# Diagonal blocks of the adjacency that carry the multiple of x in the neighbour sums

## The diff under test

`AD` holds the four 128x128 diagonal blocks of the turned adjacency, loaded by a DMA of its own. GpSimd adds the diagonal matrix to them (`DSUM`). ScalarE writes the rounded sum over the diagonal blocks in `ADJT`; VectorE takes the rest of the rounding into `DLO`, which lies in `XT_HI`'s buffer. The eight matmuls with `ADJT` so hold the multiple of x as well, and the rest is multiplied by `XH` in four rounded matmuls. This is made anew for each layer and graph, and before the last layer ScalarE puts the plain blocks back. Left out below are the import, the lines that name the semaphores, and unchanged code.

```diff
@@ -114,6 +115,11 @@
     return SETS - 1 if i == STREAM - 1 else p if (p := set_at(i, 18)) != SETS - 1 else None
 
 
+def diagonal_blocks(t, row):
+
+    return AP(tensor=t.tensor, offset=t.offset, ap=[row, [t.shape[-1] + P, NB], [1, P]])
+
+
 class Signal:
 
 
...
@@ -230,6 +236,10 @@
         DSC = two("dsc", [P, 2, NB])
         DRS = two("drs", [P, 2, NB])
         NSO = two("nso", [P, NB])
+        AD = two("adj_diag", [P, NB, P])
+        DSUM = sb("diag_sum", [P, NB, P])
+        ADJT_D = [diagonal_blocks(ADJT[s][:, :, :], list(ADJT[s][:, :, :].ap[0])) for s in SLOTS]
+        DLO = [XT_HI[s][:, 0, :].rearrange("p (m j) -> p m j", j=P) for s in SLOTS]
 
 
 
...
@@ -581,6 +595,11 @@
                         for w in range(2):
                             sp.wait_ge(*spilled[w].at(it, (1, 1)))
                     sp.dma_start(ADJT_RAW[:, :, :], adjT_v[2 * it - 2 + s]).then_inc(*adjT_loaded.step(s))
+                    if it > 1:
+                        sp.wait_ge(*act_diag.at(it, (3, s), 1))
+                    graph = adj_turned[2 * it - 2 + s]
+                    sp.dma_start(AD[s][:, :, :], AP(tensor=graph.tensor, offset=graph.offset,
+                                                    ap=[[N, P], [P * N + P, NB], [1, P]])).then_inc(*diag_loaded[s].step("d"))
 
                 sp.dma_start(W_QKV[0], chunked(Wq)).then_inc(wq_loaded, 16)
                 sp.dma_start(XT_RAW[0][0], xT_v[0]).then_inc(*xT_loaded[0].step("x"))
...
@@ -738,8 +757,7 @@
 
 
                     pe.wait_ge(*act_adjT.at(it, (s, NB - 1)))
-                    if (it, L, s, c) == (1, 1, 0, 0):
-                        pe.wait_ge(diag_made, 2)
+                    pe.wait_ge(*act_diag.at(it, (L, s)))
                     bank = work_bank(("agg", L, s, c))
                     pe.wait_ge(*bank_read(it, ("agg", L, s, c)))
                     for m in range(NB):
...
@@ -748,8 +766,10 @@
                         for n, part in enumerate((XH, XL)):
                             pe.matmul(bank[:, :], part[s][:, m, c * P:(c + 1) * P], ADJT[s][:, m, :],
                                       start=m == 0 and n == 0, stop=False)
+                    if c == 0:
+                        pe.wait_ge(*dve_diag.at(it, (L, s)))
                     for m in range(NB):
-                        last = pe.matmul(bank[:, m * P:(m + 1) * P], XN[s][:, m, c * P:(c + 1) * P], diag[L][:, :],
+                        last = pe.matmul(bank[:, m * P:(m + 1) * P], XH[s][:, m, c * P:(c + 1) * P], DLO[s][:, m, :],
                                          start=False, stop=m == NB - 1)
                     last.then_inc(*pe_agg.step((L, s, c)))
 
...
@@ -855,6 +875,7 @@
                 def adj_y(it, s):
 
 
+                    pe.wait_ge(*act_diag.at(it, (3, s)))
                     pe.wait_ge(*(dve_pre.at(it, (0, NB - 1)) if s else dve_add.at(it, (2, 1, NB - 1))))
                     for h in range(2):
                         for m in range(NB):
...
@@ -1072,6 +1093,18 @@
                     act.activation(ADJT[s][:, m, :], ADJT_RAW[:, m, :], ACT.Copy,
                                    accum_out=DEG[s][:, 0, m:m + 1]).then_inc(*act_adjT.step((s, m)))
 
+                def set_diagonal(it, L, s):
+
+                    if L == 3:
+                        act.wait_ge(*pe_agg.at(it, (2, s, DC - 1)))
+                    else:
+                        if L == 1:
+                            act.wait_ge(*act_adjT.at(it, (s, NB - 1)))
+                        else:
+                            act.wait_ge(*pe_agg.at(it, (1, s, DC - 1)))
+                        act.wait_ge(*pool_diag.at(it, (L, s)))
+                    act.activation(ADJT_D[s], (AD[s] if L == 3 else DSUM)[:, :, :], ACT.Copy).then_inc(*act_diag.step((L, s)))
+
                 def x_hi(it, L, s):
 
                     for h in range(2):
...
@@ -1213,6 +1246,7 @@
                         if TILES + LAG <= i < TILES + LAG + NB:
                             keep_adjT(it, 0, i - TILES - LAG)
                         if i == STREAM - 1:
+                            set_diagonal(it, 1, 0)
                             x_hi(it, 0, 0)
                         if (it, i) == (1, 56):
                             split_hi("W1", w_up[1][0][:, :, :], w_up[1][1][:, :, :].bitcast(F32), w1_hi)
...
@@ -1231,6 +1265,7 @@
                     x_hi(it, 0, 1)
                     for m in range(NB // 2, NB):
                         keep_adjT(it, 1, m)
+                    set_diagonal(it, 1, 1)
                     hidden(it, 1, 0, 2)
                     hidden(it, 1, 0, 3)
                     if it == 1:
...
@@ -1239,6 +1274,7 @@
                         sums(it, 1, 1, c)
                     for k in range(HIDDEN[1]):
                         hidden(it, 1, 1, k)
+                    set_diagonal(it, 2, 0)
                     x_hi(it, 1, 0)
                     if it == 1:
 
...
@@ -1253,6 +1289,7 @@
 
                     for c in range(DC):
                         sums(it, 2, 0, c)
+                    set_diagonal(it, 2, 1)
                     x_hi(it, 1, 1)
                     sums(it, 2, 1, 0)
                     inverse_rms(it, 0)
...
@@ -1260,6 +1297,8 @@
                     inverse_rms(it, 1)
                     for n, (L, s, k) in enumerate(hids2):
                         hidden(it, L, s, k)
+                        if n in (5, 7):
+                            set_diagonal(it, 3, (n - 5) // 2)
                         if (it, n) == (1, 3):
 
                             act.wait_ge(cat_made, 1)
...
@@ -1385,6 +1424,12 @@
                         dve.wait_ge(*act_xh.at(it, (L, s, h)))
                         dve.tensor_tensor(XL[s][:, rows, :], XN[s][:, rows, :], XH[s][:, rows, :], ALU.subtract
                                           ).then_inc(*dve_xl.step((L, s, h)))
+
+                def diagonal_lo(it, L, s):
+
+                    dve.wait_ge(*act_diag.at(it, (L, s)))
+                    dve.wait_ge(*(pe_qk.at(it, (1, 1, 1)) if L == 1 else pe_agg.at(it, (1, s, DC - 1))))
+                    dve.tensor_tensor(DLO[s], DSUM[:, :, :], ADJT_D[s], ALU.subtract).then_inc(*dve_diag.step((L, s)))
 
                 def sums(it, L, s, c):
 
...
@@ -1614,6 +1659,7 @@
                             normalise(it, 0, 0)
                         if i == STREAM - 1:
                             x_lo(it, 0, 0)
+                            diagonal_lo(it, 1, 0)
 
                     add_attention(it, 1, 0)
 
...
@@ -1626,6 +1672,7 @@
                     normalise(it, 0, 1)
                     hidden_lo(it, 1, 0, 1)
                     x_lo(it, 0, 1)
+                    diagonal_lo(it, 1, 1)
                     hidden_lo(it, 1, 0, 2)
                     hidden_lo(it, 1, 0, 3)
                     for c in range(DC):
...
@@ -1637,6 +1684,7 @@
                     for k in range(1, HIDDEN[1]):
                         hidden_lo(it, 1, 1, k)
                     x_lo(it, 1, 0)
+                    diagonal_lo(it, 2, 0)
                     if it < PAIRS:
                         degree_in(it, 0)
                     add_rows(it, 1, 1)
...
@@ -1650,6 +1698,7 @@
                     normalise(it, 1, 1)
                     sums(it, 2, 0, 1)
                     x_lo(it, 1, 1)
+                    diagonal_lo(it, 2, 1)
                     gram_terms(it, 0)
                     for c in range(DC):
                         sums(it, 2, 1, c)
...
@@ -1761,6 +1810,17 @@
                     pool.wait_ge(*pool_deg.at(it, (s, 4)))
                     pool.tensor_scalar(NSO[s][:, :], DRS[s][:, 0, :], -1.0, None, ALU.mult).then_inc(*pool_deg.step((s, 5)))
 
+                def diagonal_sum(it, L, s):
+
+                    if (it, L, s) == (1, 1, 0):
+                        pool.wait_ge(diag_made, 2)
+                    if L == 1:
+                        pool.wait_ge(*diag_loaded[s].at(it, "d"))
+                    if (it, L, s) != (1, 1, 0):
+                        pool.wait_ge(*(dve_diag.at(it, (2, 1), 1) if (L, s) == (1, 0) else dve_diag.at(it, (L, 0) if s else (1, 1))))
+                    pool.tensor_tensor(DSUM[:, :, :], AD[s][:, :, :], diag[L][:, :].unsqueeze(1).to_broadcast([P, NB, P]),
+                                       ALU.add).then_inc(*pool_diag.step((L, s)))
+
                 def add_log(it, s):
 
                     pool.wait_ge(*act_soft.at(it, (s, 0, 2)))
...
@@ -1814,19 +1874,23 @@
                 for it in range(1, PAIRS + 1):
                     if it == 1:
                         split_lo(w_up[1][1][:, :, :], w_up[1][1][:, :, :].bitcast(F32), w_up[1][0][:, :, :], w1_hi, w1_lo)
+                    diagonal_sum(it, 1, 0)
                     rstd(it, 0, 0)
                     pool.wait_ge(*dve_xl.at(it, (0, 0, 1)))
                     down_lo(it, 1)
+                    diagonal_sum(it, 1, 1)
                     rstd(it, 0, 1)
                     degrees(it, 0)
                     bias(it, 1, 1)
                     bias(it, 1, 0)
                     degrees(it, 1)
```

(7 more changed lines are left out.)

## The computation

```python
def layer0(x, adj):            # attention with 8 heads, masked by adj > 0
    ...
def layer1(x, adj, eps, W1, b1, W2, b2):
    aggregated = jnp.einsum('bnm,bmd->bnd', adj, x)
    h = (1.0 + eps) * x + aggregated
    return jax.nn.relu(h @ W1 + b1) @ W2 + b2
def layer2(x, adjacency, epsilon, W1, b1, rms_weight, W2, b2):
    neighbor_sum = jnp.einsum('bnm,bmd->bnd', adjacency, x)
    agg = epsilon * x + neighbor_sum
    h = agg @ W1 + b1
    return silu(rmsnorm(h, rms_weight)) @ W2 + b2
def layer3(x, adj, gamma, beta, W_self, W_neigh):
    xn = layernorm(x) * gamma + beta
    L = eye - s_out * adj * s_in           # s: degrees to the power -1/2
    return softplus(xn @ W_self + (L @ xn) @ W_neigh)
x = layernorm(x + layer_k(x, ...))         # for k = 0, 1, 2, 3
```

## The kernel as it stood

| | us |
|---|---|
| median of 3 runs | 477.95 |
| lowest | 477.3 |
| profiled execution | 477.7 |
| its span, slowest core | 475.9 |
| PE busy | 442.1 (93%) |
| DVE busy | 360.9 (76%) |
| ACT busy | 299.0 (63%) |
| POOL busy | 112.7 (24%) |

### Its profile

How to read it: one execution, slowest core, us unless ns; L and a number is a source line. 1 busy time by engine, 2 the same in 40 slices (tenths; PEclk the granted TensorE clock), 3 DMA queues, 4 the chain that set the end, 5 groups by cost and what they waited for, 6 DMA issues and landing times.

```text
span 475.9 us, 8390 instructions; the slowest of 8 cores (471.8 to 475.9 us)
## 1 busy us (share of the span) xinstructions
PE 442.1 (93%) x2978; PEld 362.2 (76%) x2978; DVE 360.9 (76%) x857; ACT 299.0 (63%) x625; POOL 112.7 (24%) x105
## 2 busy tenths in 40 slices
PE   7889999999999999999998799999999899999980
PEld 6577777667889878989886567777788876989870
DVE  5788989984788655587868898999477765577866
ACT  3458989884845228447575798997584336446552
POOL 1002100022754272020435500000279350001211
PEclk9798999999999999999999999999999999999996
DMA  7589868969900100005288488921500000000002
GB/s 172 185 219 295 193 165 215 252 141 320 306 1 1 67 0 1 1 1 200 60 240 215 119 218 201 234 88 34 181 31 1 0 1 0 2 0 1 1 0 88
DMA packets 29800, 52.98 MB, mean 111 GB/s; under 512 B 2032, under 2 KB 12400, under 8 KB 29680
## 3 DMA queue, kind: packets, MB, share of 16 engines
q1 hardware_dynamic: 29760, 52.45, 40.7%
HBM read 41.96 MB, written 14.68 MB: 119 GB/s over the span
## 4 chain that ended last, share of the span: by engine, by line
PE 73%; DVE 11%; ACT 5%; issue 4%; POOL 3%; DMA 2%; SPq 0%; POOLq 0%; DVEq 0%; ACTq 0%
PE bank L793 13%; PE bank L770 10%; PE bank L944 10%; PE bank L933 6%; PE bank L977 6%; PE bank L749 6%; PE bank L692 4%; PE bank L752 3%; PE bank L733 3%; PE bank L851 2%; PE bank L865 2%; PE bank L815 2%; DMA pT<-in_x_turned 2%; PE bank L718 2%; PE bank L887 1%
## 5 line engine op out<-in xcount | busy, mean ns | idle before, releaser
L1202 ACT ACTIVATE probs<-masked,nmax 128x512 f32<-128x512 f32 x128 | 91.9, 721 | 21.2 <-DVE nmax L1563 20.7
L1563 DVE CUSTOM_DVE_ANT_0 masked<-bank,mask 128x512 f32<-128x512 f32 x128 | 85.0, 684 | 5.4 <-PE bank L933 4.8
L944 PE MATMUL bank<-ident,probs 128*128 128x128 f32 x512 | 77.6, 276 | 3.8 <-DVE adjT_raw L1294 1.2
L944 PEld LDWEIGHTS bank<-ident,probs 128*128 128x128 f32 x512 | 62.7, 142 | 17.1 <-issue 3.8
L1442 DVE TENSOR_TENSOR hid_lo<-hid_z_cat,hid_hi 128x512 fp32r<-128x512 f32 x48 | 42.1, 882 | 38.7 <-ACT hid_z_cat L1109 31.0
L933 PE MATMUL bank<-stk 128*128 128x512 f32 x128 | 60.4, 477 | 5.0 <-DVE nmax L1563 4.9
L1194 ACT ACTIVATE pT<-bank 128x512 f32<-128x512 f32 x72 | 41.9, 588 | 2.8 <-PE bank L944 2.8
L1101 ACT ACTIVATE hid_hi<-hid_z_cat,vectors 128x512 fp32r<-128x512 f32 x32 | 23.1, 723 | 32.4 <-PE bank L793 31.7
L770 PE MATMUL bank<-stk,v_hi 128*128 128x512 f32 x128 | 41.4, 404 | 0.0
L933 PEld LDWEIGHTS bank<-stk 128*128 128x128 f32 x128 | 24.1, 189 | 19.9 <-DVE nmax L1563 14.5
L1583 DVE COPY pT<-bank 128x512 f32<-128x512 f32 x56 | 38.4, 685 | 0.8 <-PE bank L944 0.8
(11 more groups left out here) (175 smaller groups left out, 1072.1 us busy)
## 6 DMA issues: line engine op xcount, KB each, us to landing
stk<-qk_parts SPq DMA_DIRECT2D x56, 256.0 KB, 7.1
qk_parts<-adjT_raw SPq DMA_DIRECT2D x8, 512.0 KB, 4.4
adjT_raw<-in_adj_turned SPq DMA_DIRECT2D x4, 1024.0 KB, 10.5
v_lo<-whole_V SPq DMA_DIRECT2D x4, 1024.0 KB, 11.6
qk_parts<-pT SPq DMA_DIRECT2D x6, 512.0 KB, 6.2
probs<-in_adj SPq DMA_DIRECT2D x2, 1024.0 KB, 14.6
pT<-in_adj SPq DMA_DIRECT2D x2, 1024.0 KB, 15.0
res<-in_x SPq DMA_DIRECT2D x4, 512.0 KB, 10.5
```

The source lines that it names most:

```text
L944: last = pe.transpose(bank[:, k * P:(k + 1) * P], PR[:, t % PROBS, k * P:(k + 1) * P], ident[:, :])
L1202: act.activation(PR[:, i % PROBS, :], SM[:, i % MASKED, :], ACT.Exp, scale=-1.0, bias=NMAX[:, i % MASKED:i % MASKED + 1], accum_out=RS[:, ...
L1563: dve.tensor_tensor_reduce(SM[:, i % MASKED, :], banks[4 + i % SCORE_BANKS][:, :], MASK[s][:, b, :], -float(HD) ** -0.5, 3.0e38, ALU.add, ...
```

## Timing with the edit

Slower: a run takes 0.77% more time than it did.

The changed kernel took 482.17 us against 478.32 us before (medians of 8 runs each): a ratio of 1.0077 with a 95% interval of 1.0056 to 1.0099, slower by 0.8%. Some runs are slow as a whole, with one die of four cores at a lower granted clock (493.0 and 518.0 us are two of the five runs with the new matmuls alone): the ratios here leave such runs out, the medians hold them, so a gain is read from the ratio. The spans of the profiled execution lie further apart than before: 472.8 to 480.7 us over the cores, where they were 471.8 to 475.9 us. So the loss is not spread evenly, and the slowest core sets the time.

What follows compares the result with a forecast made beforehand. TensorE was taken to bound the first pair, and GpSimd the second after its first sums. Gains of 8 - 2 = 6 us against losses of 1 + 3 + 1.3 + 1 = 6.3 us gave 478.5 us, range 472 to 485.

Steps and rivals of the forecast that it cites:

- The gain on TensorE: In each neighbour sum's products with the diagonal, four rounded matmuls replace eight passes: 0.5 us freed in 16 sums, 8 us.
- What vanishes in the second pair: After the second pair's first sums the chain runs through GpSimd, so about 2 us saved ahead of that vanish.
- ScalarE's copy ahead of x's rounding: ScalarE writes the diagonal ahead of x's first rounding, about 0.6 us: 1 us lost over both pairs.
- The late load: GpSimd's add for the second graph, ahead of its row statistics, needs a new 256 KB load: 1.5 us per pair, 3 us.
- GpSimd's second add and layer 2: A second add in GpSimd's chain of the second pair costs 1.3 us, and layer 2 may cost 1 us more.
- All links together: ScalarE's copy, GpSimd's second add and layer 2, without the wait for the late load: 3.3 us lost.
- new matmuls no faster per column than the old passes and a load 3 us late: Slower case, in TensorE's diagonal products and the new load of diagonal blocks: the kernel would take 485 us.

## Looking back

### Why the prediction was right, and which of its terms were not

The forecast was 478.5 us and no clear change, from 6 us gained on TensorE and 6.3 us lost on new links; the kernel took 482.17 us, slower by 0.8%, inside the range of 472 to 485 us. The main cause of the measured loss: in the first pair, GpSimd's add of the second graph's diagonal blocks waits for a 256 KB load that lands late, and the row statistics that TensorE needs stand behind that add. With the sums made from blocks that were already there, and the late load left in place, the kernel took 478.82 us against 482.17 us, level with the kernel before (a ratio of 1.0003, 0.9981 to 1.0025). Without that wait the change would have been a draw: what TensorE wins, the other links take. That the forecast came so close is in part luck. By the ratios to the kernel before, TensorE's gain was 8 us where 6 were forecast, the links and the traffic took about 8 us where 3.3 were forecast, and the wait took 3.5 us where 3 were forecast, but in another shape.

- **The gain on TensorE.** Predicted: four rounded matmuls of 128 columns at about 100 ns in place of eight passes at 111 ns, 0.5 us a sum, 8 us in all, of which 6 reach the end. Measured with this replacement alone: a ratio of 0.9833, 8.0 us less (6.7 to 9.2), and 5 to 6 us less on the way from the first sum to the end (358.1 to 358.9 us over the cores, from 363.8 to 365.3). The new matmuls take the 100 ns of the forecast: four in 0.40 us, from their start to that of the next sum. It is the old passes that were priced too high, as they take 0.81 us between the same points and not 0.89. So a sum got shorter by 0.42 us (2.74 to 2.32), 6.7 us over 16 sums. Inside the group of four, the later starts lie 111 to 114 ns apart, little less than the 118 ns of a rounded matmul with twice the columns; the weights of both are 128x128. By the Trainium skill, page "TensorE: Matmul & The Clock Gate", section "LDWEIGHTS (loading the stationary operand)", a load takes the number of columns over 1.2 in ns, which makes an estimate of 107 ns for 128 columns; the steps of 111 to 114 ns agree with that, while the mean of 100 ns over the four lies below it. Whether the weight load sets this pace was not tested.
- **What vanishes in the second pair.** Predicted: 2 us, because the chain runs through GpSimd there. Measured with the matmuls alone: 0.9 us. The first graph's two sums still bring 0.9 us forward (15.71 us to the second graph's sums became 14.82), and only what the second graph's two sums save is lost (21.06 us from there to layer 2 became 21.05).
- **ScalarE's copy ahead of x's rounding.** Predicted: 1 us over both pairs. TensorE waits 0.6 us for x's rest before the first sum in each pair, 1.2 us in all, where before it waited for nothing. Right.
- **The late load.** Predicted: 1.5 us in each pair, 3 us in all, from a landing some 10.5 us after the issue. The 1.5 us do not follow from that: issue, landing and add end at about 122, when the statistics start anyway, so it was an allowance. On the slowest core the load took 16.3 us, the statistics started 6.5 us after their data were ready, TensorE stood idle for 5.4 us, and behind the gap it worked at half clock (granted 0.50, 1.2 GHz, from 129 to 134 us). Of the 6.5 us, 3.6 are the wait for this load; W2's load, late as well, and the add make the rest. The way from the first sum to the second graph's sums grew from 15.7 to 21.6 us. On the other cores it is 15.6 to 20.8 us; the slowest sets the time. With blocks that were already there it is 14.9 to 15.0 us on six of the cores. In the second pair the same load cost nothing: GpSimd had 0.2 to 3.4 us left behind the add before it got the statistics' data. Two separate, equal delays were the wrong picture; it is one delay, up to 6.6 us against those 15.0, that differs from core to core. That it came to 3.35 us in the time, near the 3 us forecast, is luck.
- **GpSimd's second add and layer 2.** Predicted: 1.3 and 1 us. With nothing waiting for the late load, the second pair from the second graph's sums of layer 1 to layer 2 takes 22.43 us, against 21.05 us with the new matmuls alone: 1.4 us. The sums of layer 2 behind that take 11.27 against 10.66 us: 0.6 us, a like amount in the first pair. Both right in size. A part was missing: VectorE's subtraction for the diagonal's rest took 2.54 us where it takes 0.69 alone, as it ran beside GpSimd's bias rows, and it ends last for TensorE's new matmuls. Between the second graph's two sums of layer 1 are 3.0 us where it would be 2.24.
- **All links together.** Predicted: 3.3 us without the wait. This sum was mis-sized most. In one profiled execution each, they cost about 4 us from the first sum to the end (362.3 to 364.5 us, against 358.1 to 358.9 with the matmuls alone) and 0.6 us ahead of it. By the ratios of all runs it is about 8 us (1.0003 against 0.9833; 6 to 10 by their intervals), the traffic included.
- **The traffic.** It was not in the sum. The four loads, added to the kernel before with no reader, made it 480.03 us, a ratio of 1.0022 (1.0003 to 1.0042): about 1 us.

The prediction gave 485 us for new matmuls no faster per column than the old passes and a load 3 us late. Both came true, at about 100 ns each and 2.4 to 3.6 us, and the time was 482.17 us. The 485 us were summed wrongly: by the prediction's own terms, with 7 us freed by half as many passes, that case gives about 482 us.

Two attempts to take the wait away by order alone show how tight this stretch is. With both loads issued early the kernel took 481.37 us: W2's rest, which waits for W2's load, then started at 121.2 us on the slowest core and held up the statistics instead. With the statistics moved ahead of the add it took 483.55 us: the first pair's gap was gone, but the add now lay in GpSimd's chain of the second pair, the power behind it took 3.63 us in place of 1.81, and the stretch up to layer 2 took some 3 us more.

What stays open: of the 8 us that links and traffic take by the ratios, the traces place about 4.7 us, and the loads alone cost about 1 us; the rest was not located. One part of it may be the start of the first sum. With the matmuls alone it comes 1.1 us earlier on the average core than before, and on some cores of three kernels with a moved load or add it comes at 114.3 to 120.7 us, against some 110; there TensorE stands for 2.3 to 5.3 us shortly before, in four of the six cases on something that the profile doesn't show.

### What to carry to other kernels

- An instruction put ahead of another one on an in-order engine gives it all its waits. Ask of each new link not only what it costs (1.3 us here), but when its latest input lands on the worst core, and what stands behind it.
- An engine with 24% busy time can be the chain in one stretch. Before work is given to it, read there how much idle time lies ahead of the instruction that others wait for: 1.8 to 6.7 us over the cores here, of which W2's load, the add and the new load used up all.
- Taking waits away by reordering can move them, as it did twice here: measure the whole way to the end in both pairs, since the move that cured the first pair cost more in the second.
- A single profiled execution of each kernel can mislead: here the way from the first sum gave 4 us for the links where the ratios of all runs gave 8.

### What the runs showed of the hardware that was not expected

- Four rounded matmuls of 128 columns, each with its own 128x128 weights, took 0.40 us, and eight fp32 passes of 128 columns 0.81 us: about 100 ns each. Inside a group both step by some 111 ns, little less than the 118 ns of a rounded matmul of 256 columns. So the whole gain was the second pass of each fp32 product, not a faster pass.
- GpSimd and VectorE stretched each other: VectorE's normalisation of four blocks took 1.38 us and 2.36 us beside GpSimd's add of 1.29 us, its subtraction 0.69 and 2.54 us beside the bias rows of 2.6 us each. By the Trainium skill, page "SBUF — State Buffer", section "SBUF: two separate sides", the two share one pair of ports as an exclusive lock, held for the whole instruction against a VectorE operation with two SBUF inputs or in a 2-port mode. The subtraction has two SBUF inputs and grew by 1.85 us, less than one bias row, which agrees with that; the normalisation grew by 0.98 us. No run shows that the lock is the cause.
- GpSimd's power of the degrees took 1.81 us, also beside VectorE's operations, and 3.63 us in the second pair on all eight cores once the add stood between the statistics and it. What doubled it isn't shown.
- A load of 256 KB in small pieces of 512 bytes took 8.6 to 16.7 us on one core and 7.0 to 16.3 us on another to land, often as long as the loads of 1024 KB around it (12.3 us in the median): behind a busy queue its size says little.
- 5.4 us of idle TensorE were followed by some 5 us at half clock (granted 0.50 from 129 to 134 us, 1.00 from 135 to 140 us).
